# Reordering the projection stages of an eight-core conditional-residual kernel: masks, foreign mixes, own keys and queries, and the split of W3

### Which function is being tuned?

```python
x = x + einsum('bct,bcd->bdt', x, l0_weights[cond0])              # L0: per-row 64x64 mixer over tokens
x = x + x @ W_base.T + sc1[c1] * (((x @ Wt.T) @ A[c1].T) @ B[c1].T) @ Wp.T      # L1
# L2: paged attention with a window, 8 heads, 4 key groups, head size 64
q, k, v = x @ Wq.T, x @ Wk.T, x @ Wv.T
q, k = rope(rms(q), pos), rope(rms(k), pos)
k_blocks[blk, :, off], v_blocks[blk, :, off] = k, v               # blk from block_tables: other rows' blocks too
x = x + softmax(window(q @ k_all.T * SCALE)) @ v_all @ Wo
x = x + x @ W3.T + sc3[c3] * (x @ A3[c3].T) @ B3[c3].T            # L3
```

### What does the change do?

The new order, by engine:

- VectorE makes the masks and row indices ahead of all rests of the own projection; the W_base corner addition and its rest come ahead of the adapter mask.
- TensorE transposes the own rows ahead of the place product, folds Wp later, and runs parts 0 and 1 of the own projection ahead of `mix(0)`, `mix(1)`, `mix(2)`; part 2, then `mix(3)`, then part 3. Own keys 0 and 1 and queries 0 stand ahead of the listed rows' transposes, own keys 2 and 3 between and behind them; queries 1 to 3 stay at the end.
- Wq is loaded ahead of the read-back of `listed` and split ahead of the last own part. W3 has its identity added by VectorE (GpSimd did it before) and is split in the listed stage in two whole instructions; `attend` splits nothing.
- GpSimd issues all four rounds of scatters before fetches 2 and 3. The sync engine stores fetches 2 to 7 after it has issued the W3 load.
- Tiles move in SBUF to allow this; `kv_listed` now lies on the first fetch buffer, so ScalarE waits for all stores of that buffer before it evicts listed keys. Queries are turned one set in the listed stage, one at its end, two in attention as before (one row of attention later).

```diff
@@ memory
-    m |= over(kvt_byte, (("kv_listed", [128, GP, 2, G, HD], F32),))[0]
+    m |= over(kvt_byte, (("w3h", [128, KC, D], F32R), ("w3l", [128, KC, D], F32R)))[0]
     for i in range(FETCH):
+        name, shape = (("kv_listed", [128, GP, 2, G, HD]), ("wo", [128, KC, D]))[i]
+        m |= over(at[0], ((name, shape, F32),))[0]
         m[f"fetch{i}"] = keep(f"fetch{i}", [HALF_READS, ROW])
...
@@ vector_program
+        masks()
+        for p in range(GP):
+            x1_rest(p, 0)
         dve.wait_ge(sem("weights_high"), 1)
         v.tensor_tensor(m["awl"][:], aw_ps, m["awh"][:].bitcast(F32), ALU.subtract).then_inc(sem("aw_low"), 1)
+        add_corners("raw_in", 16, "wb_added")
+        for g in range(2):
+            weight_blocks(g, sem(f"cw_in{g}"))
...
+        base_low()
         z_parts(0, z_own_ps, m["mask1"][:])
+        weight_blocks(2, sem("cw_in2"))
         rows_out(0)
-        base_low()
+        weight_blocks(3, sem("cw_in3"))
         rows_out(1)
+        rows_out(2)
         own_rest(0)
-        rows_out(2)
+        rows_out(3)
         split_low(1, "wkvl")
-        own_rest(1)
-        rows_out(3)
         scales()
-        for o in range(2, KC):
+        for o in range(1, 3):
             own_rest(o)
+        split_low(2, "wql")
+        own_rest(3)
...
-        for p in range(3):
+        for p in range(2):
             own_keys(p)
+        queries_roots(0)
         for p in range(2):
             x1_rest(p, 1)
-        own_keys(3)
+        own_keys(2)
...
+        add_corners("w3_in", 16, "w3_added")
+        x2_rest(0, 1, m["x2l_listed"], m["x2h_listed"], x2_listed[0][:])
+        dve.wait_ge(sem("idx_ready"), GP)
+        queries_turn(dve, v, m, queries, 0)
+        x2_rest(1, 1, m["x2l_listed"], m["x2h_listed"], x2_listed[1][:])
+        dve.wait_ge(sem("w3_high"), 1)
+        v.tensor_tensor(m["w3l"][:], m["raw"][:], m["w3h"][:].bitcast(F32), ALU.subtract).then_inc(sem("w3_low"), 1)
+        for o in range(2, KC):
             x2_rest(o, 1, m["x2l_listed"], m["x2h_listed"], x2_listed[o][:])
-            if o == 0:
-                split_low(2, "wql")
@@ sync_program
+        sp.wait_ge(sem(f"xg_in{GROUPS - 1}"), 16)
         sp.dma_start(dram["listed"], t["pad"]).then_inc(sem("rows_padded"), 16)
...
-        for u in range(FETCH):
-            store(u)
         sp.wait_ge(sem("raw_out"), 1)
         sp.wait_ge(sem("wb_high"), 1)
         load(m["raw"][:], "wkvt", "raw_in")
-        for u in range(FETCH, 2 * FETCH):
+        for u in range(FETCH):
             store(u)
+        load(m["pcol"][:], "pcol", "pcol_in")
+        sp.wait_ge(sem("raw_out"), 2)
+        sp.wait_ge(sem("raw_high"), 1)
+        load(m["raw"][:], "wqt", "raw_in")
         for i in range(2):
             sp.wait_ge(sem(f"scattered{i}"), 16 * GP * ROUNDS // 2)
         for p in range(GP):
             sp.dma_start(m["xn"][:, p, :], dram["listed"][128 * p:128 * p + 128]).then_inc(sem(f"x_in{p}"), 16)
-        sp.wait_ge(sem("raw_out"), 2)
-        sp.wait_ge(sem("raw_high"), 1)
-        load(m["raw"][:], "wqt", "raw_in")
-        for u in range(2 * FETCH, UNITS):
-            store(u)
         sp.wait_ge(sem("raw_out"), 3)
         sp.wait_ge(sem("raw_high"), 2)
         load(m["raw"][:], "w3t", "w3_in")
+        for u in range(FETCH, UNITS):
+            store(u)
@@ gpsimd_program
         scatter(0)
         scatter(1)
+        scatter(2)
+        scatter(3)
         for u in range(FETCH, 2 * FETCH):
             fetch(u)
-        scatter(2)
-        scatter(3)
...
-        pool.wait_ge(sem("w3_in"), 16)
-        for k in range(KC):
-            corner = m["raw"][:, k, k * 128:k * 128 + 128]
-            pool.tensor_tensor(corner, corner, m["ident"][:], ALU.add).then_inc(sem("w3_added"), 1)
@@ tensor_program
         fold_aw((2, 3))
+        own_turned()
         pe.wait_ge(step, marks["run"])
...
             lora(x2_own[o][:], o)
-            if o < 2:
-                mix(2 + o)
+            if o == 1:
+                for g in range(3):
+                    mix(g)
+            if o == 2:
+                mix(3)
...
-        for p in range(3):
+        for p in range(2):
             own_keys(p)
         pe.wait_ge(sem("mixed_out_act"), 2 * ROUNDS)
         pe.wait_ge(sem("mixed_out_dve"), 2 * ROUNDS)
+        pe.wait_ge(sem("raw_out"), 3)
+        queries_of(0)
         for p in range(2):
             listed_turned(p)
-        own_keys(3)
+        own_keys(2)
         for p in range(2, GP):
             listed_turned(p)
+        own_keys(3)
         pe.wait_ge(sem("x1_low"), 2 * GP)
+        pe.wait_ge(queries["squared"], 1)
+        thrice(z_ps, m["awh"], m["awl"], m["x1h"], m["x1l"], slice(0, 128), True).then_inc(sem("z_mm"), 1)
         pe.wait_ge(sem("mask_made"), 1)
-        thrice(z_ps, m["awh"], m["awl"], m["x1h"], m["x1l"], slice(0, 128), True).then_inc(sem("z_mm"), 1)
...
-        pe.wait_ge(sem("raw_out"), 3)
-        for p in range(GP):
-            heads_of(pe, q_ps[p].rearrange("p a b -> p (a b)"), m["x2h"], m["x2l"], slice(p * 128, p * 128 + 128),
-                     m["wqh"], m["wql"], queries["mm"])
+        for p in range(1, GP):
+            queries_of(p)
@@ scalar_program
         rows_out(0)
         rows_out(1)
+        rows_out(2)
         x2_own_out(0)
+        rows_out(3)
         split_high(1, "wkvh")
-        rows_out(2)
-        x2_own_out(1)
-        rows_out(3)
-        for o in range(2, KC):
+        for o in range(1, 3):
             x2_own_out(o)
+        split_high(2, "wqh")
+        x2_own_out(3)
...
         for o in range(KC):
             act.wait_ge(sem("x2_mm"), KC + o + 1)
             sc.copy(m["x2h_listed"][:, o, :], x2_listed[o][:]).then_inc(sem("x2_high"), 1)
             if o == 0:
-                split_high(2, "wqh")
+                act.wait_ge(sem("w3_added"), 2)
+                for i in range(2):
+                    act.wait_ge(sem(f"scattered{i}"), 16 * GP * ROUNDS // 2)
+                sc.copy(m["w3h"][:], m["raw"][:]).then_inc(sem("w3_high"), 1)
+        act.wait_ge(sem("blocks_out0"), 16 * UNITS // FETCH)
         for p in range(GP):
             key_squares(act, sc, m, banks, keys, GP + p, p, m["kv_listed"][:, p, 1])
             roots(act, sc, m, keys, GP + p, m["rs_keys"][:], m["ss_keys"][:])
-        for p in range(GP):
-            act.wait_ge(queries["mm"], p + 1)
-            act.wait_ge(sem(f"own_scattered{p}"), 16)
...
+        for p in range(1, GP):
+            queries_squares(p)
@@ attend
-                if b < 2:
-                    w3_high_part(2 * b + cc)
...
-                if 0 < 2 * b + cc < KC + 1:
-                    w3_low_part(2 * b + cc - 1)
-                if b in (1, 3) and cc == 0:
-                    queries_turn(dve, v, s, queries, (b + 3) // 2)
+                if b in (2, 4) and cc == 0:
+                    queries_turn(dve, v, s, queries, b // 2 + 1)
```

More of the change, by code:

```diff
@@ L113, in memory @@
     own_byte = at[0]
+    m["kv_own"] = keep("kv_own", [128, GP, 2, G, HD])
+    m["x_own"] = nc.alloc_sbuf_tensor_at("x_own", [128, ROWS_A_PART * D], F32, offset=own_byte)
     m["q"] = keep("q", [128, OPAIRS, H, HD])
-    m["x_own"] = nc.alloc_sbuf_tensor_at("x_own", [128, ROWS_A_PART * D], F32, offset=own_byte)
-    m["kv_own"] = nc.alloc_sbuf_tensor_at("kv_own", [128, GP, 2, G, HD], F32, offset=own_byte)
     late_byte = at[0]
@@ L120, in memory @@
     m |= over(late_byte, (("xg", [128, GROUPS, ROWS_A_PART * D], F32),))[0]
[L121 to L124, removed]
+    late_end = at[0]
+    m |= over(late_byte, (("slow_x", [128, GP, D], F32), ("slow_mix", [128, GP, 128], F32), ("slow_cw", [128, GP, T], F32),
+                          ("kv_slow", [128, GP, 2, G, HD], F32), ("slow_ints", [128, PAIRS - OPAIRS, 2], I32),
+                          ("slow_conds", [128, B - OWN], I32), ("slow_cw_idx", [128, PAIRS - OPAIRS], I32),
+                          ("slow_rope_idx", [128, PAIRS - OPAIRS], I32), ("slow_dest", [128, PAIRS - OPAIRS], I32),
+                          ("slow_mask", [128, B - OWN], F32)))[0]
     free_byte = at[0]
@@ L192, in memory @@
     a = {}
-    to = [kvt_byte]
+    to = [free_byte]
     def tile(name, shape, dt=F32):
@@ L200, in memory @@
     a["kvt"] = [tile(f"kvt{i}", [CP, CHUNKS, 2, G, HD]) for i in range(4)]
[L201 to L205, removed]
     a["qs"] = [tile(f"qs{i}", [128, 2, 2, H // 2, T], F32R) for i in range(2)]
@@ L210, in memory @@
     a["pt"] = [tile(f"pt{g}", [CP, CHUNKS, 128]) for g in range(G)]
+    assert to[0] <= kvt_byte, (to[0], kvt_byte)
+    to[0] = late_byte
+    for name in ("kh", "kl"):
+        a[name] = [tile(f"{name}{i}", [128, 2, NPOS], F32R) for i in range(2)]
+    a["a3"], a["b3"] = tile("a3", [128, KC, E3 * R]), tile("b3", [128, D])
     a["ot"] = tile("ot", [128, 2, KC, T])
@@ L214, in memory @@
     a["outs"] = [tile(f"outs{i}", [128, D]) for i in range(2)]
-    assert to[0] <= kvt_byte, (to[0], kvt_byte)
+    assert to[0] <= late_end, (to[0], late_end)
     return m, a
```

(90 more changed lines are left out.)

16 lines of the change are left out of this document (removed).

### What does the profiler show before the change?

The page is one execution under the profiler, slowest core; times in us unless marked ns, Lnnn a source line. Parts: engine busy times, 40 slices in busy tenths (PEclk is TensorE's granted clock), DMA queues, the critical chain, the costliest instruction groups (busy, mean ns, idle before and its releaser), DMA issues.

```text
span 257.6 us, 3619 instructions; the slowest of 8 cores (247.5 to 257.6 us)
## 1 busy us (share of the span) xinstructions
PE 204.7 (79%) x1249; PEld 152.0 (59%) x1249; DVE 144.6 (56%) x445; ACT 91.3 (35%) x214; POOL 80.1 (31%) x85
## 2 busy tenths in 40 slices
PE   0549494979579968399999926957999799999884
PEld 0444443635336836278888715745787478678672
DVE  2992618465063284625278477599799458646020
ACT  1020013322423431204133426646556455543310
POOL 2604720047555603601713487001353030000000
PEclk9976869899959997979999985895799999999999
DMA  6999799767484299794932158200331222010101
GB/s 144 307 317 311 187 340 326 154 206 240 111 253 143 56 208 396 165 242 160 318 140 110 38 149 246 84 1 0 109 97 45 74 81 74 0 43 0 41 4 48
DMA packets 10892, 38.44 MB, mean 149 GB/s; under 512 B 2928, under 2 KB 3780, under 8 KB 7956
## 3 DMA queue, kind: packets, MB, share of 16 engines
q0 software_dynamic: 5808, 18.81, 26.5%
q1 hardware_dynamic: 4818, 19.02, 23.2%
q10 hardware_dynamic: 242, 0.32, 0.5%
HBM read 29.17 MB, written 13.93 MB: 167 GB/s over the span
## 4 chain that ended last, share of the span: by engine, by line
PE 39%; DVE 7%; ACT 6%; issue 4%; another core or an unknown queue 1%; ACTq 0%
PE bank L295 8%; PE bank L876 6%; PE bank L1323 4%; PE bank L1336 4%; PE bank L1275 4%; PE bank L1357 3%; PE bank L1288 3%; ACT attn_prob L1447 2%; PE bank L1299 1%; PE bank L1361 1%; DVE attn_prob L1547 1%; PE bank L1347 1%; DVE attn_prob L1553 1%; DVE attn_kl L1557 1%
## 5 line engine op out<-in xcount | busy, mean ns | idle before, releaser
L1263 POOL DMA_INDIRECT attn_kvt<-blocks,row_idx x24 | 25.2, 1049 | 45.3 <-PE bank L1323 37.3
L770 POOL DMA_INDIRECT listed<-stage,list_idx x16 | 18.9, 1179 | 30.6 <-DVE stage L579 27.1
L1447 ACT ACTIVATE attn_prob<-attn_prob,attn_low 128x336 f32<-128x336 f32 x32 | 18.1, 568 | 20.3 <-DVE attn_low L1547 16.9
L867 PE MATMUL bank<-xg,blocks 32*128 32x512 f32 x128 | 17.7, 697 | 5.7 <-DVE stage L577 5.7
L1547 DVE CUSTOM_DVE_ANT_0 attn_prob<-bank,attn_mask 128x336 f32<-128x336 f32 x32 | 14.9, 504 | 11.6 <-PE bank L1288 10.7
L1288 PE MATMUL bank<-attn_kh,attn_qs 64*128 64x336 f32 x64 | 13.3, 414 | 7.0 <-DVE attn_low L1547 4.6
L1275 PE MATMUL bank<-ident,attn_prob 128*112 128x128 f32 x96 | 17.9, 298 | 0.0
L1336 PE MATMUL bank<-attn_ot,wo 128*128 128x128 f32 x128 | 15.7, 277 | 1.0 <-issue 1.0
L867 PEld LDWEIGHTS bank<-xg,blocks 32*128 32x128 f32 x128 | 7.6, 220 | 14.3 <-issue 14.0
L1336 PEld LDWEIGHTS bank<-attn_ot,wo 128*128 128x128 f32 x128 | 14.8, 192 | 1.8 <-issue 1.8
L1323 PE MATMUL bank<-attn_pt,attn_kvt 112*64 112x128 f32 x192 | 15.0, 294 | 0.0
(11 more groups left out here) (264 smaller groups left out, 492.5 us busy)
## 6 DMA issues: line engine op xcount, KB each, us to landing
blocks<-fetch SPq DMA_DIRECT2D x8, 672.0 KB
listed<-in_pad SPq DMA_DIRECT2D x1, 1032.0 KB
xn<-listed SPq DMA_DIRECT2D x4, 258.0 KB, 9.3
wt<-in_wt SPq DMA_DIRECT2D x1, 1024.0 KB
x_own<-in_x_rows SPq DMA_DIRECT2D x1, 1024.0 KB, 13.4
wpt<-in_wpt SPq DMA_DIRECT2D x1, 1024.0 KB, 15.6
raw<-in_wbt SPq DMA_DIRECT2D x1, 1024.0 KB
raw<-in_wkvt SPq DMA_DIRECT2D x1, 1024.0 KB
```

The source lines that it names most:

```text
L770: pool.indirect_dma_start(dram["listed"], bass.IndirectOffsetOnAxis(ap=m["list_idx"][:, n:n + 1], axis=0), m["stage"][:, n % STAGED, :], None,
L867: mm = pe.matmul(banks[s][:], m["blocks"][rows, g, u].rearrange("p h d -> p (h d)"), m["xg"][rows, g, D * u:D * u + D], start=(u == 0), st ...
L1263: pool.indirect_dma_start(kvt[row % QUAD][0:CP, c].rearrange("p k g d -> p (k g d)"), None, by_position, bass.IndirectOffsetOnAxis(ap=s["r ...
L1447: sc.activation(p, p, ACT.Exp, bias=low[:, b % 2, g:g + 1], scale=-1.0, accum_out=rsum[:, b % 2, g:g + 1]).then_inc(exped, 1)
```

### How long did it take before?

| | |
|---|---|
| median of 3 runs | 256.87 us (256.76 to 257.18) |
| profiled execution: own time / span of its slowest core | 259.4 us / 257.6 us (core 1) |
| spans of the other cores | 247.5 to 255.2 us |
| TensorE busy | 204.7 us (79%) |
| VectorE busy | 144.6 us (56%) |
| ScalarE busy | 91.3 us (35%) |
| GpSimd busy | 80.1 us (31%) |
| mean granted TensorE clock, core 1 | 0.901 |

### What did the forecast say?

A relay of four engines and two DMA queues before attention was taken as the path; gains of 3 + 1.5 + 1.6 = 6.1 us became 3 + 1.5 - 0.5, 4 us net: 253.0 us, between 248.0 and 259.0.

### What happened to the run time?

The kernel now needs 5.1% more time.

The changed kernel takes 271.55 us (median of 5, 269.06 to 282.06) against 257.18 us for the kernel before on the same chip: ratio 1.051, 95% interval 1.044 to 1.058. It is 14 us slower; 253.0 us was forecast, 248 to 259.

A forecast was written before the change was run, and what follows sets the result against it.

The forecast's parts named there:

- the 4.15 us wait for stage buffers: Ahead of attention: mixes start about 6 us later, behind two own-projection parts; this TensorE wait should cover most of it.
- The fetch rounds: Cache fetches before attention: three rounds of fetch and store, about 13 us each, from about 85 to near 130 us.
- The named way to a slower kernel: Fetch rounds end at 136 us, not 130; listed keys and gathers slip 6 us, kernel takes 259 us; slower overall 0.30.
- The wait for Wq on ScalarE: ScalarE waits for Wq to land before evicting the last own part, which the own keys need; no size given.
- The gains: Time taken from the path before and in attention: 3 + 1.5 + 1.6 = 6.1 us, 4 us net.
- the 0.5 us that the net sum takes off: In the net sum 3 + 1.5 - 0.5, about 4 us less; the prediction names no source for the 0.5.
- Queries turned ahead of attention: Start of attention: first keys wait only for their gather, start near 151 us; some 3 of 5.13 us idle come back.
- Clock and order ahead of the listed adapter product: TensorE, own keys ahead of that product keep the clock up: 24 matmuls take 5.5 us, not 7.15, so 1.6 us.
- W3 split outside attention: W3 rest leaves attention; one part of 0.60 us stood in the chain, with siblings and casts 1.5 us gained.
- The mixes' order: Before attention: mixes about 6 us later behind two own-projection parts, mostly covered by the stage-buffer wait; no separate loss in the sum.

### Why was the prediction wrong?

**The main cause.** The foreign mixes moved behind two parts of the own projection, and the fourth behind part 2. Taking that move alone out of the changed kernel brought the ratio to the kernel before from 1.051 (1.044 to 1.058) to 0.993 (0.986 to 1.000). A larger move of the same kind, made alone in the kernel before (its first mix started at 59.2 to 63.0 us, in the changed kernel at 47.0 to 55.9), took it from 256.75 to 276.74 us. The later fetches of the cache added to it: with two of them back in their old place and the mixes still late, the lowest time was 1.021 of the kernel before, not 1.048. The mixed rows are the head of the longest relay: stage, scatter to DRAM, read-back, projection, keys, scatter, gather, attention. The own projection is not.

**The step that failed** was the sentence that the mixes start about 6 us later and that the 4.15 us wait for stage buffers should cover most of this. The first half was right: on core 3 the first mix went from 48.99 to 55.91 us, 6.9 us later. The second half took a wait for slack. TensorE waited there for the landing of scatters that are themselves fed by the first mix: in the changed kernel their last issue ended at 66.9 us and ScalarE could write the buffers at 74.0, 7.1 us later. Start the first mix later, and the end of that wait moves too, here by 3.8 us on VectorE (third drain at 70.31 us before, 74.09 after), so the wait covered 3.1 of the 6.9 us, not most of them. The larger part, 7.4 us, was a term that the prediction put at nothing: part 2 of the own projection between that drain and the fourth mix. The order on VectorE put the rest of own part 0 behind the waiting drain, and TensorE needed that rest for part 2. So TensorE idled 6.7 us instead of 3.3, and part 2 then took 6.1 us at a granted clock of 0.52, where it had taken 3.4 us at 1.00. Together the fourth mix started 11.2 us later (71.80 to 82.97 us), the last scatter went out 11.5 us later (83.19 to 94.69), and attention's first gather 13.2 us later (145.61 to 158.84). With only the fourth mix put ahead of part 2, it started 1.4 us behind that drain and the ratio fell to 1.030 (1.022 to 1.038).

The Trainium skill, "DMA: Bandwidth & Descriptors", section "Anatomy of one DMA — SWDGE (gpsimd) path", puts a fixed part of about 2 us on a DMA issued by GpSimd, most of it the receipt that the last byte has landed in the target memory. The trace has more: 7.1 us on core 3 from the last issue of the round to its release, and 5.0 to 7.2 us on the six cores of the changed kernel where the drain waited beyond the mix. The measurement decides: a ring of buffers drained by scatters is to be timed by its own rows.

**The fetch rounds: the mechanism right, the start wrong.** The prediction had three rounds of fetch and store from about 85 us to about 130 us, with ScalarE waiting for the last store ahead of the listed keys. With the mixes in their old places this is what came: first of these rounds issued at 82.84 us, ScalarE released at 130.81. In the changed kernel itself they began at 95.93 and ended at 140.70 us, because GpSimd issues them behind all scatters, which were 11 us late. The named way to a slower kernel (rounds ending at 136 us, 259 us in all) was taken, but as a consequence: the rounds began late, and the prediction had no cause for that. The wait for Wq on ScalarE, which it named without a price, was 5.4 us on core 3. The first of the stores took 11.13 us where the last took 4.55 us; it ran beside the read-back of the listed rows and the load of W3. The Trainium skill says in the same page, section "Issuing engines are not separate DMA queues", that DMAs started by the scalar, sync or GpSimd engine run on the same 16 DMA engines and interleave. The trace fits this, 11.13 us against 4.55, but all three transfers were issued by the sync engine, so it does not test the part on different issuers.

How much do they cost? With fetches 2 and 3 back in their old place and the mixes late, the lowest time was 263.14 us, 1.021 of the kernel before. Part of the delay was recovered, but ScalarE could then take the listed keys from TensorE at 139.3 us only, 10 us later than before. With the mixes back, the kernels with late and with early fetches can't be told apart (lowest 255.12 and 253.35 us, medians 258.81 and 258.68). So late fetches add about half of the loss behind late mixes and no cost that shows without them. The listed keys' buffer over a fetch buffer, seen as a wait of 7.3 us on ScalarE, cost about 1 us at most: without it ScalarE was 5.8 us earlier (134.9 against 140.7 us), but GpSimd waits for the same stores, and the first gather moved from 158.84 to 157.60 us only.

**The gains, 6.1 us forecast, 4 us net of what was held to be lost.** With mixes and fetches back and all else changed, the lowest time was 253.35 against 257.74 us, but the other four executions of that kernel took 258.36 us or more, so a gain of the whole kernel is not shown. Of the single terms (the 0.5 us that the net sum takes off stands there without a source):
- Queries turned ahead of attention, 3 us of a 5.13 us wait. Nearly right: from the first gather's issue to the first keys transposed core 3 took 8.9 us before, 6.5 in the changed kernel and 6.4 with mixes and fetches back, 2.5 us less, and waited for the gather alone. The gather's third part took 3.9 us from issue to landing in the changed kernel, not 2.
- Clock and order ahead of the listed adapter product, 1.6 us. Right on core 3 only: with mixes and fetches back 24 matmuls took 5.78 us there, 7.15 before, but 8.40 us on core 1, the slowest of that execution, behind 3.5 us of idling.
- W3 split outside attention, 1.5 us. Not seen: from the first keys transposed to the end core 3 took 100.7 us before, 101.9 after, 101.8 in the kernel with mixes and fetches back. In both later kernels VectorE of core 3 idled 4.9 us in the second row of attention, with its scores done (until 176.43 and 161.42 us), where the kernel before has no such wait; in the changed kernel it stands in the chain that ended last. What held it is open, so whether the split's gain is real but lost there, or was never on the path, was not settled.
- The mixes' order was also held to be free in this sum, and masks made early were given no worth. With them early the own adapter product no longer waits 3.7 us for row indices, but with the late order TensorE then only waits for the rest of W_base, at 47.66 us.

**Which cores.** The loss fell mostly on one die. Core 4 lost 5.3 us (247.5 to 252.8), core 3 lost 12.0. On core 4 the first mix started at 46.96 us after the change, as early as before (46.80); there the earlier transposes and masks paid for the two own parts. On core 3 the fold of the adapter reached ScalarE at 35.9 us, on core 4 at 27.1 (36.6 and 28.9 before the change), and the own parts stood behind that. Before, the first mixes of both cores had started within 2.2 us of each other; an order that hangs the head of the relay on a value whose arrival varies by 9 us made that variation part of the time of the slowest core. On the die with the early fold the late mixes alone cost nothing that shows: with the two fetches back and the mixes still late, its cores took 243.5 to 247.6 us in the profiled execution, against 247.5 to 251.4 in the kernel before. So the loss there came with the late fetches.

### What carries over to other kernels?

A wait that a profile shows ahead of an instruction is slack only if what it waits for does not move with the change: follow it back, here through buffer, scatter and drain to the very mix that was to be moved. Price also each piece of work that now stands between the end of the wait and the work that it released, at the clock that it will be granted behind the idling. Put the work that feeds the longest relay through memory first on every in-order engine, and let work that is needed later fill the waits; never put a wait of the relay ahead of an eviction that the filling work needs. When fetches or stores leave a stretch in which the queues are busy anyway, look whether that leaves an empty stretch, here 12 to 36 GB/s for some 33 us, and a row of dependent rounds behind it.

### What was unexpected?

- The adapter fold's eviction on ScalarE began at 26.6 to 29.2 us on the cores of one die and at 32.1 to 37.8 us on those of the other, in all eight profiled kernels, the one before the change among them; on the second chip it was the other die. ScalarE and VectorE of such a core show idling there that the profile puts down to no instruction of the core (9.3 us on ScalarE, 5.4 us on VectorE, on core 3), while GpSimd goes on. No run was made on its cause.
- A round of four scatters released its buffers 7.1 us after the last was issued, though little was moved: rows out of bounds are left out, and the whole traffic of the core from 61.9 to 74.1 us, with two such rounds in it, was 0.43 MB, 35 GB/s.
- In one execution of the kernel with mixes and fetches back the 24 matmuls ahead of the listed rows' product took 5.78 us on core 3, at a granted clock of 1.00, and 8.40 us on core 1, at 0.66.
